# Reading VO back inside the attention stage, and two shared-expert jobs placed ahead of the sorted blocks

**Profiler page.** The page is one execution under the profiler, slowest core; times in us unless marked ns, Lnnn a source line. Parts: engine busy times, 40 slices in busy tenths (PEclk is TensorE's granted clock), DMA queues, the critical chain, the costliest instruction groups (busy, mean ns, idle before and its releaser), DMA issues. The chain is left out here.

```text
span 1806.8 us, 34129 instructions
## 1 busy us (share of the span) xinstructions
PE 1649.4 (91%) x11460; PEld 1379.4 (76%) x11460; DVE 1503.5 (83%) x1239; ACT 1364.0 (75%) x2382; POOL 1319.2 (73%) x601
## 2 busy tenths in 40 slices
PE   7978899999989999999999998999998969998897
PEld 3424888888878888888888887888887847776684
DVE  6575899999999999989999998999997445554367
ACT  3555999999889999989999997999995033332232
POOL 0053899999989999989999998999998002220633
PEclk9968999999999999999999999999998989997999
DMA  8741554444634444444444453444445173000563
GB/s 297 204 7 55 163 147 149 143 145 137 185 119 147 147 139 145 144 153 133 142 146 145 139 170 118 140 145 142 146 147 182 52 214 122 0 1 4 172 204 124
DMA packets 204331, 244.51 MB, mean 135 GB/s; under 512 B 80211, under 2 KB 166447, under 8 KB 203967
## 3 DMA queue, kind: packets, MB, share of 16 engines
q1 hardware_dynamic: 184735, 217.86, 39.4%
q10 hardware_dynamic: 16416, 16.78, 2.8%
q0 software_dynamic: 3072, 8.39, 1.5%
HBM read 199.46 MB, written 42.50 MB: 134 GB/s over the span
## 5 line engine op out<-in xcount | busy, mean ns | idle before, releaser
L937 POOL TENSOR_TENSOR prod<-x,C_all 128x1024 f32<-128x1024 f32 x496 | 1179.6, 2433 | 41.8 <-DVE x L849 40.1
L849 DVE TENSOR_TENSOR_SCAN x<-decay,inp 128x1024 f32<-128x1024 f32 x512 | 1140.3, 2271 | 19.2 <-PE inp L772 9.5
L745 ACT ACTIVATE inT<-duT,B_now 128x256 f32<-128x256 f32 x1536 | 640.0, 496 | 30.2 <-PE inp L772 22.9
L781 PE MATMUL yT<-ident,prod 128*128 128x128 f32 x4096 | 552.9, 278 | 43.8 <-POOL prod L937 6.0
L751 ACT ACTIVATE decay<-delta,rates_now 128x1024 f32<-128x1024 f32 x512 | 558.2, 1137 | 10.3 <-DVE x L849 10.3
L781 PEld LDWEIGHTS yT<-ident,prod 128*128 128x128 f32 x4096 | 451.1, 142 | 105.9 <-POOL prod L937 102.8
L767 PE MATMUL inp<-ident,inT 128*128 128x128 f32 x3072 | 430.9, 277 | 24.9 <-DVE x L849 15.1
L767 PEld LDWEIGHTS inp<-ident,inT 128*128 128x128 f32 x3072 | 344.1, 142 | 62.8 <-DVE x L849 32.6
L772 PE MATMUL inp<-B_diag,duT 128*128 128x128 f32 x2048 | 314.5, 276 | 0.5 <-DMA C_all<-C_dram 0.5
L772 PEld LDWEIGHTS inp<-B_diag,duT 128*128 128x128 f32 x2048 | 270.7, 193 | 0.9 <-DMA C_all<-C_dram 0.9
L1109 POOL TENSOR_TENSOR p<-p,den 128x1232 f32<-128x1232 f32 x16 | 36.0, 2248 | 119.7 <-DVE den L1073 119.7
(11 more groups left out here) (184 smaller groups left out, 1190.7 us busy)
## 6 DMA issues: line engine op xcount, KB each, us to landing
C_all<-C_dram SPq DMA_DIRECT2D x256, 512.0 KB, 3.8
B_diag<-diag_dram SPq DMA_DIRECT2D x256, 128.0 KB, 3.6
diag_dram<-duT ACTq DMA_DIRECT2D x2, 8192.0 KB, 26.0
xs_dram<-zero SPq DMA_DIRECT2D x2, 2944.0 KB, 17.3
eo_dram<-eo SPq DMA_DIRECT2D x46, 128.0 KB, 2.5
xs<-xs_dram SPq DMA_DIRECT2D x22, 256.0 KB, 3.5
sz_dram<-sz SPq DMA_DIRECT2D x8, 512.0 KB, 2.6
sz_q<-sz_dram SPq DMA_DIRECT2D x4, 1024.0 KB, 7.2
```

What stands on the lines that cost most here:

```text
L745: last = nc.scalar.activation(inT[n % N_T][:, c, :], chunks(quarter)[:, c, :], ACT.Identity, scale=B_now[s][:, c, col:col + 1])
L781: last = nc.tensor.matmul(yT[:, c, k * P:(k + 1) * P], prod[i % N_PROD][:, c * P:(c + 1) * P], mem["ident"][:], start=False, stop=False, i ...
L849: nc.vector.tensor_tensor_scan(state[i % N_STATE][:], decay[i % N_DECAY][:], inp[i % N_IN][:], 0.0, ALU.mult, ALU.add).then_inc(scan_done, 1)
L937: nc.gpsimd.tensor_tensor(prod[i % N_PROD][:], state[i % N_STATE][:], C_all[n % N_C][:], ALU.mult).then_inc(prod_done, 1)
```

**Timings so far.**

- time, median of 3 runs: 1806.49 us (1803.44 to 1807.25)
- the profiled execution: its own time, its span: 1808.56 us, 1806.8 us
- TensorE busy, mean granted clock: 91%, 0.962
- context stage, from its first matmul to its last copy: 1432.9 to 1460.4 us
- granted clock from 1461.5 to 1478 us, and from 1478 to 1500 us: 0.60, 0.91
- first matmul of the attention stage that reads VO: 1494.83 us
- experts stage, first instruction: 1640.0 us
- 16 scatters of batch 0, starts of the first and the last: 1668.4, 1687.7 us
- 16 gathers of batch 1, start of the first: 1775.4 us

**Task.**

```python
x = _layernorm(x + _L0_attn_ref(x, ...))            # mixer, in front of all that follows
# cross attention, 16 heads of 64
q = x @ Wq; k, v = jnp.split(context @ Wkv, 2, axis=-1)   # then split into heads
sim = jnp.clip(jnp.where(mask, einsum('bhid,bhjd->bhij', q, k) * SCALE, max_neg), -5.0, 5.0)
out = einsum('bhij,bhjd->bhid', softmax(sim), v) ... @ Wo + bo
x = _layernorm(x + out)
# feed-forward
top_v, top_i = jax.lax.top_k(xf @ Wr + expert_bias, 2)
h = jax.nn.silu(gate) * up                          # per expert, 128 wide
out = einsum('te,ted->td', rw, h @ Wd)
out = out + jax.nn.silu(xf @ Sg) * (xf @ Su) @ Sd   # shared expert, 256 wide
x = _layernorm(x + out)
```

**Change tried.** The three reads of VO for each batch move from the end of the context stage to the head of SyncE's list in the attention stage, behind the wait for the stores. The wait for them moves to TensorE, at the first output matmul of each turn of four blocks. The tile vo that the stores read from, and the semaphore of the stores, are now allocated around both stages. In the experts stage up(4) and up(5) are moved to stand behind down(1) and ahead of the sorted blocks, with silu(4), silu(5), mix(4) and mix(5) on the other engines, and TensorE waits for mix(5) before the blocks, since both use the same PSUM banks.

```diff
 # stage_context
-        vo = sb("vo", [S2, NB, H, D])
+        vo = mem["vo_heads"]
...
-            sp.wait_ge(stored, 16 * NB)
-            for b in range(NB):
-
-                vo_b, vo_to = mem["vo_dram"][b], mem["vo"][:, b]
-                sp.dma_start(vo_to[:, 0:HJ_CHUNKS - 1, :], vo_b[0:(HJ_CHUNKS - 1) * P, :].rearrange("(c p) e -> p c e", p=P)).then_inc(ld_vo, 16)
-                sp.dma_start(vo_to[0:HJ_LAST, HJ_CHUNKS - 1, :], vo_b[(HJ_CHUNKS - 1) * P:HJ, :]).then_inc(ld_vo, 16)
-
-                sp.dma_start(vo_to[HJ_LAST:HJ_LAST + 1, HJ_CHUNKS - 1, :], io["L0_xattn_bo"].unsqueeze(0)).then_inc(ld_vo, 16)
-            sp.wait_ge(ld_vo, 16 * 3 * NB)
 # stage_attention, SyncE: the same reads, in front of the loads of the experts' weights
+            sp.wait_ge(mem["vo_stored"], 16 * NB)
+            for b in range(NB):
...
 # stage_attention, TensorE
             def outputs(turn, s):
                 n = turn * TURN + s
                 pe.wait_ge(added, n + 1)
+                if s == 0:
+                    pe.wait_ge(ld_vo, 16 * 3 * NB)
 # stage_experts, ScalarE
-            for q in range(2 * BPB):
+            for q in range(2 * BPB + 2):
                 silu(q)
 # stage_experts, VectorE
             add(2)
             add(3)
+            mix(4)
+            mix(5)
...
-            mix(4)
             invert(0)
             normalize(0, 4)
-            mix(5)
+            mix(6)
             normalize(4, 8)
-            mix(6)
             combine(8, 10)
 # stage_experts, TensorE
-                if q == 2 * BPB:
+                if q == 2 * BPB + 2:
                     pe.wait_ge(xsT_copied, XJ)
                     pe.wait_ge(mixed_x, XJ)
...
             down(1)
+            up(4)
+            up(5)
             pe.wait_ge(added, PAIRS // 2)
+            pe.wait_ge(mixed_s, 2 * BPB + 2)
             pe.wait_ge(table_done, NB)
...
-            up(4)
-            up(5)
             up(6)
             down(2)
             up(7)
             down(3)
```

More of the change, by code:

```diff
@@ L79, in stage_context @@
         dve_emptied = sem("dve_emptied")
-        limits_done, stored, ld_vo = sem("limits_done"), sem("stored"), sem("ld_vo")
+        limits_done, stored = sem("limits_done"), mem["vo_stored"]
         sd_done, rs_done = sem("sd1_done"), sem("rs1_done")
@@ L963, in stage_attention @@
         o_ps = [ctx.enter_context(nc.psum_tensor(f"o_ps{i}", [P, D], F32)) for i in range(2)]
+        ld_vo = sem("ld_vo")
         ld_experts, ones_set, warmed, zeroed = sem("ld_experts"), sem("ones_set"), sem("warmed_sqrt2"), sem("zeroed")
@@ L987, in _ @@
         def _(sp):
+            sp.wait_ge(mem["vo_stored"], 16 * NB)
+            for b in range(NB):
+                vo_b, vo_to = mem["vo_dram"][b], mem["vo"][:, b]
+                sp.dma_start(vo_to[:, 0:HJ_CHUNKS - 1, :], vo_b[0:(HJ_CHUNKS - 1) * P, :].rearrange("(c p) e -> p c e", p=P)).then_inc(ld_vo, 16)
+                sp.dma_start(vo_to[0:HJ_LAST, HJ_CHUNKS - 1, :], vo_b[(HJ_CHUNKS - 1) * P:HJ, :]).then_inc(ld_vo, 16)
+                sp.dma_start(vo_to[HJ_LAST:HJ_LAST + 1, HJ_CHUNKS - 1, :], io["L0_xattn_bo"].unsqueeze(0)).then_inc(ld_vo, 16)
             sp.dma_start(mem["w_r"][:], io["L0_ffn_Wr"].rearrange("(k p) e -> p k e", p=P)).then_inc(ld_experts, 16)
@@ L1339, in _ @@
             deviations(0)
-            for q in range(2 * BPB, 2 * CH):
+            for q in range(2 * BPB + 2, 2 * CH):
                 silu(q)
@@ L1703, in build @@
         mem["vo"] = sb("vo_in", [P, NB, HJ_CHUNKS, D])
+        mem["vo_stored"] = ctx.enter_context(nc.semaphore("vo_stored"))
         mem["upper"] = sb("upper", [P, NB * S2])
@@ L1708, in build @@
             mem[name] = sb(name, shape)
-        stage_context(nc, io, mem)
-        stage_attention(nc, io, mem)
+        with ExitStack() as folded:
+            mem["vo_heads"] = folded.enter_context(nc.sbuf_tensor("vo_heads", [S2, NB, H, D], F32))
+            stage_context(nc, io, mem)
+            stage_attention(nc, io, mem)
         stage_experts(nc, io, mem)
```

**Predicted.** The prediction saw all engines bound by VO's read between context and attention, and the experts stage's end set also by the gathers; -11.2 - 1.2 + 1.4 = -11.0 gave 1795.5 us, eight in ten 1791.5 to 1798.5.

**Effect.** The kernel now needs 0.57% less time.

| | before | after |
|---|---|---|
| time, median of 8 runs each | 1804.97 us (1801.38 to 1809.12) | 1794.54 us (1792.39 to 1797.66) |
| ratio | | 0.9943, 95% interval 0.9927 to 0.9959 |
| the profiled execution's span | 1806.8 us | 1795.2 us |
| TensorE busy, mean granted clock | 1649.4 us, 0.962 | 1642.2 us, 0.966 |

The account below looks back on a forecast made before the run.

Parts of the forecast that it names:

- The gap: Between context and attention, all engines stand still for VO's read; attention should begin near 1460.8 us, 11.2 us earlier.
- The way to the slower side: In attention, VO's read held up by the store and weight loads until the first output waits; about 1809 us.
- The clock behind the gap: Attention's first scores ran at about half speed, clock 0.60; a short gap saves up to 2.3 us, 1.2 counted.
- The two jobs ahead of the blocks: Experts stage: two up jobs of 3.45 us each overrun the 5.1 us hole; the end moves by about 1.4.
- the blocks start 3.1 us later: Experts stage: 1687.7 + 6.9 + 1.4 gives 1696.0 us, where the blocks began at 1692.83 before.
- the full clock gives 1.2 us back: Experts stage, first blocks: without idle time they run at full clock, returning about 1.2; the blocks end 1.9 later.
- the gathers absorb another 0.5: End of experts stage: last gather lands about 1796.9, its combine starts at 1797.47, so only 0.5 us is spare.
- The idle time between up(5) and the blocks: Experts stage: silu and mix behind the two jobs take 1.4 us, as the same step cost 1.41 before down(1).
- TensorE's saving is lost because the gathers set the end: End of experts stage: TensorE has 6.9 us less behind the blocks, but gathers 1.9 us late move the end.
- The sum: Whole kernel: -11.2 gap, -1.2 clock, +1.4 jobs make -11.0, so 1795.5 us, 0.6% faster.

**Why the prediction held, and where its steps were off.**

**The main cause.** The kernel got faster (1804.97 to 1794.54 us) because SyncE no longer holds all engines at the end of the context stage until VO has been read back. VectorE's idle time between the two stages fell from 11.67 to 0.56 us, and with VO's read moved alone the kernel took 1791.53 us against 1804.65.

**The gap, forecast 11.2 us: right.** The trace shows 11.12. The stages now follow one another 0.55 us apart, the read runs beside the first scores, and the first matmul that needs it started 18.4 us behind its issue without waiting. The way to the slower side that the prediction named, a first output held up until the read has landed, did not come.

**The clock behind the gap, forecast 1.2 and at most 2.3 us: too small.** It was 2.5. The prediction counted half of what it held possible, without a reason from the trace, and its upper end left out the two transposes ahead of the scores. It also took 0.60 for the clock just behind the gap; that is the mean from 1461.5 to 1478 us, most of the gap included, and from 1472 to 1478 it was 0.50. With the read moved the granted clock stayed at 1.0, the first scores took 4.41 us in place of 6.68, and the first output came 20.28 us behind attention's start in place of 22.81. Weighed with the granted clock of each stretch, the 6.68 us are 4.4 us at the full clock; with the two transposes ahead of them (0.69 us, now 0.44) that is 2.52 us, so the clock accounts for the difference. Before, the clock fell while TensorE stood idle for 13 us, and in all four kernels without the gap it stayed up through the first scores, so the idle time is the likely cause. It is not shown to be the only one: with TensorE kept busy for 11.4 us, into the old gap, the clock still fell 0.9 us after TensorE had resumed, and the scores took 6.05 us.

**The two jobs ahead of the blocks, forecast +1.4 us: right in direction, about half the size.** The forecast was that the blocks start 3.1 us later, that the full clock gives 1.2 us back, and that the gathers absorb another 0.5. Against the profile of before the experts stage became 2.5 us longer, and against the kernel with only VO's read moved 3.5 us. Three terms were mis-sized. The idle time between up(5) and the blocks was put at 1.4 us and was 2.32: loading the first block's owner into a register stood behind the wait for mix(5), and with the load ahead of it the idle time was 1.41. The full clock that the filled hole was to give the first blocks, 1.2 us, came only in part: after the 2.3 us of idle time the blocks still started at 0.50, and the stretch from the first transpose to the first expert output matmul took 5.55 us in place of 5.99. With the two jobs moved and VO's read left in place, the same 2.3 us of idle time left the clock at 1.00 and the stretch took 4.89, so the 1.2 is possible and differs between executions. And the gathers had less to spare than 0.5 us: the prediction took 2.4 us from a gather's issue to its landing, the length of a scatter, where the last gather took 2.75. The last combine came 2.84 us behind the start of the last gather when it waited for it, and 2.95 when it did not, so only 0.1 was free.

**TensorE's saving is lost because the gathers set the end: right.** Before, the end hung on TensorE's last job behind the blocks, and the last gather had landed only 0.1 us before VectorE asked for it; with that work 6.9 us shorter the end hangs on the gathers, which start when the blocks end. With two jobs ahead the last combine came 109.3 to 110.0 us behind the first read of sorted rows in three kernels; with none or one it came 106.2 to 107.5 behind it in five. With one job, which nearly fits the hole, it was 106.78: no cost and no gain.

**The sum.** Forecast -11.2 - 1.2 + 1.4 = -11.0; by the profiles -11.1 - 2.5 + 2.5, with -0.4 from stretches that the change does not touch. Two errors, 1.3 us too little gain at the clock and 1.1 us too little cost at the jobs, cancelled. The time of 1794.54 is close to 1795.5, and that closeness is in part luck: the large term, the gap, was right, and the two small ones were off in opposite directions.

**What stays open.** From the first expert output matmul to the last, the profile of before took 72.4 us and the others 71.0 to 71.6, with the same instructions. The difference stands in one place: along the chain of waits 17 of the 43 pairs of expert output matmuls took more than 0.44 us in the profile of before, 1.45 us more in all than at 0.43 each, at a granted clock of 1.00; with the whole change 2 did, 0.11 us in all. What held them is not shown. It is the main reason that the jobs cost 2.5 us against one baseline and 3.5 against the other. What makes the clock fall behind one short pause and not behind another was not isolated either. And the whole change was not timed side by side with VO's read alone, so that the 3.0 us between their medians (1794.54 and 1791.53) rest on the traces for support.

**What to carry to other kernels.**

A wait at the end of a stage for data that the next stage needs only late costs all engines its whole length; put the load at the head of the next stage and the wait in front of its first reader, and look at the clock of the matmuls behind the old wait, which can add to the gain (here 2.5 us to 11.1). Before filling a hole on one engine, compare the length of the filling, with its followers and every register load behind its wait, with the hole, and ask what the work behind really hangs on: here it was a chain of DMAs that starts when the blocks end, so that work taken from TensorE's tail was worth next to nothing and an overrun went straight to the end. Two errors of a microsecond can hide in a good total; compare the stretches, not only the sum.

**What the runs showed of the hardware.**

- Pauses of about the same length ended differently. After 1.95 us of idle time (head of attention, whole change) the clock stayed at 1.0 through the scores; after 2.32 us ahead of the blocks it was 0.50 at once in one profiled execution and 1.00 for the next 5 us in another, with the same instructions around it; and with 13 matmuls in the gap it stayed at 1.0 for 3.2 us of idle time and fell 0.9 us after TensorE had resumed.
- The second group of 32 router matmuls of 8 columns took 6.99 us in six of the eight profiled executions, 4.67 in one and 3.88 in one, with the same instructions. The granted clock was 0.50 over the 6.99 us of before and 0.94 over the 3.88. The first group took 4.3 to 4.9 us in seven of the eight and 7.00, at 0.50, in the one whose second took 4.67. Where the second took 3.88, the scatters came 2.7 us earlier, as much as the effect that was looked for.
- A register load behind a semaphore wait on TensorE cost 0.9 us of idle time (2.32 against 1.41 us).
